# Four graph layers in one kernel: tile numbers loaded in the sum phases, the last records stored by SyncE, the late weights folded between the attentions

## The edit

Four things are changed together.

- **Tile numbers.** A pass no longer reads its 40 tile numbers at its start. Each is read from the next pass's records right after its chunk of the sum phase. In the first pass of each attention, where no sum phase comes before, the reads stand between the masks and products. After the last pass a dummy load of records keeps the counts equal. TensorE's order in the first attention is changed too: the scores of a group are turned between the products of the later ones.
- **Last records.** SyncE stores the records of the last two of 11 groups of units and the padding, with a start that VectorE computes ahead.
- **Early gathers.** GpSimd, in their place, gathers the first 24 chunks of the first attention inside the scan's block; the other 16 follow in the attention's.
- **Late weights.** They are folded by TensorE at the beginning of the stage between the attentions (`after0`), and kept by ScalarE instead of VectorE.

```diff
@@ scan, SyncE
-                for i in range(RING):
-                    sp.wait_ge(row_out[i], 32 * (NT // RING))
+                sp.wait_ge(q["record_free"], -(-EARLY // QUAD))
+                g.load_first(sp, 0, EARLY)
...
+                    for k, b in enumerate((B - 2, B - 1)):
+                        sp.wait_ge(q["record_ready"], b + 1)
+                        sp.sem_inc(m.tick, 1)
+                        for i in range(len(QUADS[b])):
+                            with sp.Fori(0, sp.snap(many[k * QUAD + i], min_val=1, max_val=CH)) as c:
+                                at = sp.snap(at_chunk, min_val=0, max_val=MAX_CHUNKS - PAD)
+                                sp.dma_start(edges[:, bass.ds(at, 1), :], recs[b % 2][:, bass.ds(c + i * CH, 1), :]).then_inc(q["last_stored"], 16)
+                                sp.reg_add(at_chunk, at_chunk, 1)
+                                sp.reg_add(stored, stored, 1)
...
@@ scan, GpSimd
-                        if b:
+                        if 0 < b < B - 1:
                             store(b - 1)
-                    store(B - 1)
...
+                    for i in range(RING):
+                        pool.wait_ge(row_out[i], 32 * (NT // RING))
+                    pool.wait_ge(q["adj_free"], NT - BUFS + 5)
                     pool.sem_inc(m.tick, 1)
...
+                    first_gathers(pool, m, g, 0, EARLY)
@@ attend
-        def load_tiles(eng, regs):
-            for c in range(PASS):
-                eng.reg_load(regs[c], rec[0:1, c, W_TILE:W_TILE + 1])
-            return [eng.snap(r, min_val=0, max_val=NT - 1) for r in regs]
+        def load_tile(eng, regs, c):
+            eng.reg_load(regs[c], g.rec[0:1, c, W_TILE:W_TILE + 1])
+
+        def tile_number(eng, regs, c):
+            return eng.snap(regs[c], min_val=0, max_val=NT - 1)
@@ attend, TensorE
-                    if not folded:
-                        pe.wait_ge(m.late_in, LATE_LOADS * 16)
-                        fold_late_weights(nc, m, pe, psum)
-                        pe.wait_ge(m.late_kept, 5)
...
-                        tiles = load_tiles(pe, regs)
...
+                                    if opening:
+                                        for c in range(i * GROUP - GROUP, i * GROUP):
+                                            load_tile(pe, regs, c)
+                                    own_part(i - 1)
...
                             nc.tensor.matmul(bank_sum[c % 4][:, 0:hw], one_hot(place, c), rows_of(c, 1)[:, 0, 0:hw],
                                              start=True, stop=True).then_inc(q["sum_ready"], 1)
+                            load_tile(pe, regs, c)
+                        pe.sem_inc(q["tiles_taken"], 1)
@@ attend, VectorE
-                        tiles = load_tiles(dve, regs)
+                        ahead = 2 if folded else GROUP
                         for i in range(sets):
...
+                            if first:
+                                for c in range(i * ahead, (i + 1) * ahead):
+                                    load_tile(dve, regs, c)
...
                         for c in range(PASS):
                             merge(c)
+                            load_tile(dve, regs, c)
                             if not folded and c + ahead < PASS:
                                 weigh(c + ahead)
@@ after0
             @block.tensor
             def _(pe):
+                pe.wait_ge(m.late_in, LATE_LOADS * 16)
+                fold_late_weights(nc, m, pe, psum)
                 for g in range(groups):
...
             @block.scalar
             def _(act):
+                keep_late_weights(nc, m, act, psum)
                 for g in range(groups):
```

More of the change, by code:

```diff
@@ L290, with scan @@
 STEP_AT = {v: t for t, v in enumerate([3, 5, 7, 9, 11] + list(range(12, 12 + NT - 4)))}
-def scan(nc, m, sem, psum, edges, adj, neigh, table0, table1):
+def scan(nc, m, sem, psum, edges, adj, neigh, table0, table1, g):
     A, adj_in = m.adj_rows, m.adj_in
@@ L384, in _ @@
                     sp.dma_start(A[T % BUFS], tile_rows(adj, T)).then_inc(adj_in[T % BUFS], 16)
-                for i in range(RING):
-                    sp.wait_ge(row_out[i], 32 * (NT // RING))
+                sp.wait_ge(q["record_free"], -(-EARLY // QUAD))
+                g.load_first(sp, 0, EARLY)
+                with ExitStack() as rc:
+                    at_chunk, stored = (rc.enter_context(sp.register(f"scan_sp_{n}")) for n in ("at", "stored"))
+                    many = [rc.enter_context(sp.register(f"scan_sp_nch{i}")) for i in range(2 * QUAD)]
+                    sp.wait_ge(q["begin_ready"], 1)
+                    sp.sem_inc(m.tick, 1)
+                    sp.reg_load(at_chunk, begin_i[0:1, 0:1])
+                    sp.reg_mov(stored, 0)
+                    for k, b in enumerate((B - 2, B - 1)):
+                        for i in range(len(QUADS[b])):
+                            sp.reg_load(many[k * QUAD + i], nch[b % 2][0:1, i:i + 1])
+                    for k, b in enumerate((B - 2, B - 1)):
+                        sp.wait_ge(q["record_ready"], b + 1)
+                        sp.sem_inc(m.tick, 1)
+                        for i in range(len(QUADS[b])):
+                            with sp.Fori(0, sp.snap(many[k * QUAD + i], min_val=1, max_val=CH)) as c:
[3 more added lines that the diff above has]
+                                sp.reg_add(stored, stored, 1)
+                    sp.wait_ge(q["consts"], 2)
+                    sp.sem_inc(m.tick, 1)
+                    for extra_chunks in range(0, SPARE, QUAD * CH):
+                        if extra_chunks:
+                            sp.reg_add(at_chunk, at_chunk, QUAD * CH)
+                        at = sp.snap(at_chunk, min_val=0, max_val=MAX_CHUNKS - QUAD * CH)
+                        sp.dma_start(edges[:, bass.ds(at, QUAD * CH), :], blank[:, :, :]).then_inc(q["last_stored"], 16)
+                    sp.reg_add(stored, stored, SPARE // (QUAD * CH))
+                    sp.wait_ge(q["last_stored"], sp.snap(stored) * 16)
+                    sp.sem_inc(m.tick, 1)
             @block.scalar
@@ L859, in _ @@
                                 count(b + 1)
+                        if b == B - 1:
+                            for k, last in enumerate((B - 2, B - 1)):
+                                s.done(nc.vector.tensor_copy(counted[:, k * QUAD:k * QUAD + len(QUADS[last])], nch[last % 2][:, 0:len(QUADS[last])]))
+                            s.done(nc.vector.tensor_reduce(used[:, :], total[:, :], AX.X, ALU.add))
+                            s.wait()
+                            s.done(nc.vector.tensor_reduce(begin[:, :], counted[:, :], AX.X, ALU.add))
+                            s.wait()
+                            nc.vector.tensor_tensor(begin_i[:, :], used[:, :], begin[:, :], ALU.subtract).then_inc(q["begin_ready"], 1)
                         if b:
@@ L942, in fold_late_weights @@
     for c in range(2):
-        last = nc.tensor.matmul(psum[1][:, 0:D], m.ones[:, :], m.N3T[:, c, :], start=(c == 0), stop=(c == 1))
+        last = nc.tensor.matmul(psum[5][:, 0:D], m.ones[:, :], m.N3T[:, c, :], start=(c == 0), stop=(c == 1))
     last.then_inc(m.late_folded, 1)
@@ L1009, in wait_landed, with first_gathers @@
         eng.wait_ge(self.landed[gather_group(c)], it * (16 * (b - a)) + 16 * (b - a))
-def first_gathers(pool, m, g):
-    pool.wait_ge(g.rec_in, 16)
+def first_gathers(pool, m, g, a, b):
+    pool.wait_ge(g.rec_in, 16 if a == 0 and b <= EARLY else 32)
     pool.sem_inc(m.tick, 1)
-    for c in range(PASS):
+    for c in range(a, b):
         g.chunk(c)
@@ L1108, in _ @@
                             sp.sem_inc(m.tick, 1)
+                        sp.wait_ge(q["tiles_taken"], it)
+                        sp.sem_inc(m.tick, 1)
                         sp.wait_ge(q["copied"], it)
                         sp.sem_inc(m.tick, 1)
-                        g.load(sp, it)
+                    with sp.register(f"{tag}_done") as done:
+                        sp.reg_mov(done, 1)
+                        with sp.Fori(1, n) as it:
+                            records_used(it)
+                            g.load(sp, it)
+                            sp.reg_add(done, done, 1)
+                        records_used(sp.snap(done))
+                    g.load(sp, 0)
             @block.gpsimd
@@ L1206, in own_part, with turns, scores_turned @@
                                 c = i * GROUP + u
-                                last = nc.tensor.matmul(bank[:, (at + u) * ow3:(at + u + 1) * ow3], one_hot(back, c), tile_of(own_s, tiles[c], ow3),
-                                                        start=True, stop=True)
+                                last = nc.tensor.matmul(bank[:, (at + u) * ow3:(at + u + 1) * ow3], one_hot(back, c),
+                                                        tile_of(own_s, tile_number(pe, regs, c), ow3), start=True, stop=True)
                             last.then_inc(q["own_ready"], 1)
[L1211 to L1216, removed]
```

(77 more changed lines are left out.)

102 lines of the change are left out of this document (50 added, 52 removed).

## The computation

```python
# layer 0: 8 heads of 32, softmax over the neighbours j of every node i
Wh = (x @ W.T).reshape(n, H, D)
e = leaky_relu(s_dst[:, None, :] + s_src[None, :, :], 0.2)
attn = softmax(where(adj > 0, e, NEG), axis=1)
h_prime = einsum('ijh,jhd->ihd', attn, Wh)          # then a norm over the nodes, relu
# layer 1: one head, keys of 32, values of 128
ws = leaky_relu(einsum('nh,mh->nm', x_att, neib_att), 0.01)
out = concatenate([x @ Wfx + bfx, softmax(where(adj > 0, ws, NEG), axis=1) @ value], axis=1)
# layers 2 and 3: sums over the neighbours, with W_self, W_nb, W_comb, w_self, w_neigh
```

## Baseline

| | before |
|---|---|
| median of 3 runs | 1208.64 us (1205.27 to 1208.71) |
| the profiled execution | 1206.15 us, span 1204.6 us, mean granted clock 0.69 |
| VectorE busy | 715.7 us (59%) |
| TensorE busy | 638.4 us (53%) |
| GpSimd busy | 488.8 us (41%) |
| ScalarE busy | 424.6 us (35%) |

### Its profile

The page is one execution under the profiler, slowest core; times in us unless marked ns, Lnnn a source line. Parts: engine busy times, 40 slices in busy tenths (PEclk is TensorE's granted clock), DMA queues, the critical chain, the costliest instruction groups (busy, mean ns, idle before and its releaser), DMA issues. The chain is left out here.

```text
span 1204.6 us, 15081 instructions
## 1 busy us (share of the span) xinstructions
PE 638.4 (53%) x3198; PEld 472.5 (39%) x3198; DVE 715.7 (59%) x1733; ACT 424.6 (35%) x964; POOL 488.8 (41%) x608
## 2 busy tenths in 40 slices
PE   0276667761134394367399247326679565078330
PEld 0154545541023243233277235214558443057330
DVE  3678999999313693699954275444744545711117
ACT  0287777770003303003265064316445000465000
POOL 1135454454357067005880004710006775057760
PEclk9988777776555595578555557557789778588555
DMA  7947889960043022000110001100022221000003
GB/s 264 426 170 265 328 328 336 367 273 29 4 139 85 11 62 81 0 1 15 44 36 5 3 1 28 47 12 0 35 105 74 81 77 56 1 3 2 1 0 140
DMA packets 38972, 118.52 MB, mean 98 GB/s; under 512 B 16697, under 2 KB 26448, under 8 KB 33624
## 3 DMA queue, kind: packets, MB, share of 16 engines
q1 hardware_dynamic: 13768, 78.79, 16.8%
q0 software_dynamic: 19776, 30.28, 8.9%
q10 hardware_dynamic: 5328, 8.39, 1.9%
HBM read 107.08 MB, written 15.71 MB: 102 GB/s over the span
## 5 line engine op out<-in xcount | busy, mean ns | idle before, releaser
L1002 POOL DMA_INDIRECT l_rows<-table,l_rec_next x80 | 105.2, 1315 | 126.2 <-PE bank L1241 103.0
L1487 POOL DMA_INDIRECT far_rows<-table,l_rec x64 | 66.1, 1033 | 138.3 <-issue 138.3
L1625 POOL DMA_INDIRECT far_rows<-table,l_rec x80 | 83.2, 1040 | 72.2 <-issue 72.2
L1002 POOL DMA_INDIRECT hbuf<-table,l_rec_next x48 | 50.7, 1057 | 58.2 <-PE bank L1241 34.9
L1135 ACT ACTIVATE hbuf<-bank 128x384 f32<-128x384 f32 (+1 forms) x4 | 1.5, 384 | 206.1 <-PE bank L1183 206.1
L1420 DVE TENSOR_TENSOR acc<-acc,bank 128x264 f32 (+1 forms) x160 | 57.0, 356 | 21.2 <-PE bank L1241 16.1
L638 POOL DMA_DIRECT2D table<-row x32 | 18.1, 566 | 114.0 <-ACT row L422 71.1
L599 POOL DMA_DIRECT2D edges<-rec x79 | 42.6, 540 | 48.5 <-issue 30.7
L1519 PE MATMUL bank<-far_rows,l_place 128*128 128x256 f32 x128 | 43.4, 507 | 33.0 <-DVE acc L1564 16.9
L1356 DVE TENSOR_TENSOR l_place_h<-iota_row_h,l_rec 128x512 bf16<-128x512 bf16 x40 | 24.4, 687 | 57.2 <-issue 57.2
L1564 DVE TENSOR_TENSOR acc<-acc,bank 128x256 f32 x80 | 33.7, 421 | 40.7 <-PE bank L1519 16.4
(11 more groups left out here) (344 smaller groups left out, 2075.6 us busy)
## 6 DMA issues: line engine op xcount, KB each, us to landing
adj_rows<-in_adj_dram SPq DMA_DIRECT2D x12, 2048.0 KB, 11.8
hbuf<-in_adj_dram SPq DMA_DIRECT2D x8, 2048.0 KB, 10.3
acc<-in_adj_dram SPq DMA_DIRECT2D x8, 2048.0 KB, 12.1
gathered_rows<-in_adj_dram SPq DMA_DIRECT2D x4, 2048.0 KB, 7.6
table<-row POOLq DMA_DIRECT2D x32, 136.0 KB, 6.5
nT<-_L_gnn_neigh_turned_dram ACTq DMA_DIRECT2D x16, 256.0 KB, 12.8
x<-in_x_dram ACTq DMA_DIRECT2D x3, 1024.0 KB, 10.7
table<-far_rows SPq DMA_DIRECT2D x3, 1024.0 KB, 3.8
```

The source lines that it names most:

```text
L1002: self.nc.gpsimd.indirect_dma_start(self.chunks[c], None, self.table[:, :], bass.IndirectOffsetOnAxis(ap=self.rec[:, c, W_J:W_J + 1].bitca ...
L1487: nc.gpsimd.indirect_dma_start(G[j][:, u * D:(u + 1) * D], None, table[:, :], bass.IndirectOffsetOnAxis(ap=rec[:, u, W_J:W_J + 1].bitcast( ...
L1625: nc.gpsimd.indirect_dma_start(G[:, j * GROUP + u:j * GROUP + u + 1], None, table[:, :], bass.IndirectOffsetOnAxis(ap=rec[:, u, W_J:W_J + ...
```

## Timing with the edit

Change in run time: -2.8%.

| | before | changed |
|---|---|---|
| median | 1206.95 us (1204.72 to 1208.71, 4 runs) | 1172.40 us (1170.84 to 1174.31, 4 runs) |
| ratio | | 0.9715, 95% interval 0.9690 to 0.9741 |
| profiled execution, span | 1204.6 us | 1169.2 us |
| VectorE busy | 715.7 us | 716.6 us |
| TensorE busy, mean granted clock | 638.4 us, 0.69 | 654.6 us, 0.676 |

The account below looks back on a forecast made before the run. It took a serial chain with almost nothing beside it (records, gathers, late weights' fold, then tile-number reads opening each pass) as the bound; 22 + 5 + 19 + 8 - 6 - 3 = 45 us less gave 1163 us, range 1146 to 1184.

Parts of the forecast that it names:

- the fold with 22 us by itself: First attention's first pass: without the late weights' folding ahead of it, its opening can start some 22 us sooner.
- SyncE's stores and the early gathers together: End of the scan: SyncE storing the last records while GpSimd gathers 24 chunks should end it about 5 us sooner.
- the first opening: First attention's first pass: 22 us sooner without the fold, plus 5 us from the scan's sooner end.
- the losses: Between the attentions 6 us lost to the fold, and in the sum phases 3 us lost to register loads.
- 10 and 8 us for the two passes of the first attention: First attention: 10 us from spread number loads in the first pass, 8 us until last scores meet their gather in the second.
- 9 and 0 us for those of the second: Second attention: 9 us of idle time saved in the first pass, nothing in the second, which already waited for a gather.
- 27 us forecast for three passes: Moved number reads: 10 and 9 us in the attentions' first passes, 8 us in the first attention's second pass.
- The 8 us of the first attention's second pass: There the last scores, at 493.56 us before, would next meet their gather, landed near 485: 8 us gained.
- The second pass of the second attention: Scores at 790.55 us already waited 5.32 us for a gather, so no gain was taken there.
- 3 us expected: Sum phases: register loads of 0.36 us on VectorE, expected behind running instructions, 3 us lost.
- The fold between the attentions: Stage between the attentions: the fold's 11 us there overlap partly with other work, 6 us lost.
- The way to a slower end: Loads not hidden: 160 chunks pay VectorE's 0.36 and TensorE's 0.48 us in series, 134 us, about 1245 us; slower 0.04.

## Review

### Why the prediction was right, and where its sum was off

The prediction had 45 us less, 1163 us, with a range from 1146 to 1184; the kernel came to 1172.40 us, 34 us less. Direction and range held; the account behind them holds only in part.

**The main cause: the first attention's first pass begins sooner, and finds its gathers done.** In the traces its last score group starts at 369.66 us instead of 402.45, 32.8 us sooner. The span lost 35.4 us, for behind this point gains of 22.9 us and losses of 20.3 us nearly cancel. Of the 32.8 us, 2.8 are the scan's end, 21.6 the opening that no longer waits for the fold of the late weights, and 8.3 a shorter way from the opening to that group. The parts of the change that stand behind this don't add up one by one. With the late weights folded ahead of the pass again, everything else changed, the kernel took 1186.17 us; with the 24 early gathers put back behind the scan it took 1190.69: the fold's place is worth some 14 us and the early gathers 15 to 18 us, each where the other stands. The moved fold alone, in the kernel before, gained 4 us: the pass opened 20 us sooner and then waited for gathers that come 1.3 us apart, until 396.46. The chain of 40 gathers, the last of them issued at 391.78 us in the kernel before, lay just behind the fold.

**The step that failed: each part was priced by itself.** The prediction credited the fold with 22 us by itself. To SyncE's stores and the early gathers together it gave 5 us, the time by which the scan would end sooner; that the gathers then end sooner got no price. The opening did come 21.6 us sooner, and the scan ended 2.8 us sooner. But the early gathers' real worth, 15 to 18 us, is that they start at 295.98 instead of 339.30 and so let the earlier opening count. That the sum came out near is partly luck: the 22 us booked on the fold alone could be had only with the early gathers, which the prediction valued for another reason. Along the traces, the first opening came 24.5 us sooner where the prediction had 27, the way from the openings to the scores got 25.6 us shorter in three passes where it had 27, and the losses were 14.7 us where it had 9; these make the 9.6 us between the 45 us forecast and the 35.4 us of the span.

**The openings: right in size for the wrong reason.** The prediction took 10 and 8 us for the two passes of the first attention and 9 and 0 us for those of the second, all from the moved reads; up to the scores the traces show 8.3 and 11.1, 6.2 and 5.3. With the reads put back at the start of the passes and all else changed, the kernel took 1179.81 us: the moved reads are worth only 7 to 8 us in all, 15.1 us in three openings less 5.1 us in the last sum phase and some smaller losses. In the first attention, 4.7 and 4.8 us of the gain were there with the reads put back too. They are put down to TensorE's new order, which the prediction left out: the scores are turned between the products, and VectorE's wait for that turn went from 5.5 and 5.2 us to 0.95 and 0.89. No run took that order back alone. So it was luck that 27 us forecast for three passes met 25.6. The 8 us of the first attention's second pass were worked out from a gather landed near 485 us; its last gather was issued at 480.43, so by the median of 2.8 us to landing it landed nearer 483 (an estimate). The second pass of the second attention was rightly given nothing: 5.3 us gained there are the 5.3 lost in the sum phase before it, both inside a stretch that the gathers hold at 59.49 us.

**The sum phases: 3 us expected, 5.3 lost.** The first attention's hides the reads (30.57 us before, 30.68 after), since each chunk there has two VectorE instructions of 0.42 us in a step of 0.69, and a read of about 0.35 us (40 in a row left VectorE idle for 14.0 to 14.6 us in the kernel before) runs beside them; only its second pass lost 0.9 us. That agrees with the Trainium skill, "Perfetto Trace Analysis", section "DVE / Act Engine Instruction", by which the sequencer is ready for the next instruction as soon as it has pushed one, ahead of that one's execution in the engine. The second attention's step is one instruction of 0.29 us and a wait, 0.51 us in all, and there the read doesn't fit: the step became 0.645. Without VectorE's reads it was 0.584, without TensorE's it stayed 0.645, so VectorE's read sets it. What keeps the 0.584 from 0.51 is open: TensorE's own read, or its clock, which was 0.50 there against 0.91 before. In the first pass the gathers hide the longer step; in the last it costs 5.3 us, for numbers that no pass uses. With the reads put back at the start of the passes these 5.3 us were gone but for 0.2.

**The smaller terms.** The fold between the attentions was put at 6 us and cost 4.6. From the last score group (in the second attention the end of the scores) to the sums the four passes lost 1.0, 1.6, 0.7 and 0.3 us that the prediction hadn't foreseen; the first two passes keep that loss with the reads put back (their 20.6 and 30.2 us from last scores to sum phase against 19.6 and 28.6 before), so the reads' places are not its cause; the tile number turned into an address at each use, or the new order, may be, and no run separates these.

**The way to a slower end** that the prediction named, every chunk paying both engines' reads in series, didn't come: one attention hides them, and in the other TensorE's reads cost nothing beside VectorE's (0.645 us a step with and without them).

Two terms of the sum were thus mis-sized: the early gathers' end was put at nothing beyond the scan's 5 us (15 to 18 measured, with the fold gone), and the moved reads' was too high (27 us in three passes less 3 in the sums, against 7 to 8 measured; some 9.5 us of the rest were there without them, by the rows from TensorE's order).

### What to carry to other kernels

When a wait at the head of a stage is removed, look for the chain that ends next: here a chain of 40 gathers, 1.3 us apart, ended only 6 us sooner than the pass needed it, so that moving a fold of 22 us alone gave 4 us; where the gathers had been started early, it was worth some 14. Work moved into another phase is free only where that phase's step has room for it: a read of 0.35 us vanished in a step of 0.69 us with 0.84 us of overlapping instructions and lengthened one of 0.51. And the last turn of a loop shouldn't read ahead for a turn that doesn't come: the last sum phase got 5.3 us longer here, of which leaving out VectorE's reads alone gave back 2.4 in the trace.

### What the hardware showed that wasn't expected

**The same fold ran faster in its new place.** Its first eight matmuls took 3.78 us before and 1.97 us after. The granted clock by stretches of the kernel before; the columns are window, length, busy time of TensorE, its weight loads, VectorE, ScalarE and GpSimd, then the clock, the DMA share and GB/s:

```profile
340.00:350.00 10.00, 0.00 (x0) 0.00 (x0) 0.00 (x0) 0.00 (x0) 7.56 (x9) 0.50 0.80 239
350.00:354.00 4.00, 3.85 (x9) 3.15 (x10) 0.00 (x0) 0.00 (x0) 3.08 (x4) 0.50 0.38 102
```

The same view of the changed kernel, around the fold's new place:

```profile
500.00:512.00 12.00, 9.73 (x29) 4.16 (x28) 10.69 (x31) 0.00 (x0) 0.00 (x0) 1.00 0.00 1
512.00:521.00 9.00, 7.58 (x32) 4.68 (x32) 8.77 (x9) 2.67 (x6) 7.63 (x3) 1.00 0.06 14
```

Before, TensorE had been idle for 37 us, and the matmuls ran at 0.50, the lower of its two levels (1.2 GHz); after, it came out of the sum phase at 1.00 (2.4 GHz) and kept it. The fold's 11.3 us became 8.5, and its first sixteen matmuls account for that: 3.78 and 2.92 us before, 1.97 and 1.89 after. With the fold put back ahead of the first pass, everything else changed, the first eight took 3.78 us again.

**The reads in the sum phases went with a lower clock.** In the kernel before, TensorE came into the second attention's last sum phase at 0.50 and rose in it to the higher level (0.98 over 824 to 841 us); with the reads put back at the start of the passes it rose in the same way. In the changed kernel, and without either engine's reads alone, it stayed at 0.50 to the end of that phase. No run separates the cause.

**Gathers inside the scan took no longer than in the attention.** The 24 took 0.99 to 1.19 us each, most 1.00, with 0.30 us between two, also beside VectorE's searches of 4.42 us. Between the attentions, beside VectorE's instructions over 1024 to 4096 columns, some gathers took 2 to 4 us and others 1.00 us; the rows show that they fall together, and no run shows the cause. From the changed kernel's timeline:

```profile
301.46 4.42 DVE L851 FIND_INDEX8 J<-vals,adj_rows 128x8 uint32<-128x4096 int32 x1
302.61 1.00 POOL L1039 DMA_INDIRECT hbuf<-table,l_rec_next  x1 [0.30 <-issue]
...
519.87 1.96 POOL L1039 DMA_INDIRECT l_rows<-table,l_rec_next  x1 [0.30 <-issue]
...
523.26 4.42 DVE L1967 TENSOR_TENSOR gathered_rows<-hbuf 128x4096 f32<-128x4096 f32 x1
...
524.41 4.15 POOL L1039 DMA_INDIRECT l_rows<-table,l_rec_next  x1 [0.30 <-issue]
```

GpSimd's rows show the issue alone: from issue to landing a gather of the first attention took 2.9 us (median). This agrees with the Trainium skill, "Perfetto Trace Analysis", section "DMA Instruction — SWDGE (GPSIMD)", by which the end that the profiler gives is that of writing the descriptors, and not that of moving the data.
